# Graph network layer: rows fetched singly for a tile of every fifth chunk, and TensorE's edge loop written out

### What is the reference?

```python
def reference(x, src, dst, e, w1, b1, w2, b2, wg, bg, wu, bu):   # N = 6250 nodes x 128, E = 200000 edges x 64
    h = jnp.maximum(_layernorm(x, axis=-1), 0.0)
    msg_in = jnp.concatenate([h[src], h[dst], e], axis=-1)       # dst is sorted
    messages = jax.nn.silu(msg_in @ w1 + b1) @ w2 + b2
    messages = messages * jax.nn.sigmoid(msg_in @ wg + bg)
    agg = segment_sum(messages, dst, N)
    deg = segment_sum(ones(E), dst, N)
    agg = agg / jnp.maximum(deg, 1.0)[:, None]
    return x + jax.nn.silu(jnp.concatenate([h, agg], axis=-1) @ wu + bu)
```

### What does the change do?

A tile of single rows comes in every fifth chunk from chunk 9 on (38 tiles) and no longer in every seventh (28); ScalarE issues its half of the rows in two parts a half chunk, one ahead of the sigmoid and one behind it. TensorE's loop over pairs of chunks is written out, in the same order of products. The first half of the last chunk, all of it repeated edges, is left out, and the second half has three tiles. The own rows of the last six quads are made in the loop, after halves 80, 88, ... 120; before, one was made at the start of the loop and four at its end. In the first stage the table load for the square root comes ahead of the input, SyncE issues most of the loads of x, the first quad's products come before the second's transposes, and VectorE splits the biases and checks the windows ahead of the destination table. Bases of windows are read in groups of 16.

```diff
-SPAN = 7
-DIRECTS = CHUNKS // SPAN
+HALVES = 2 * CHUNKS - 1
+SPAN = 5
+DIRECTS = CHUNKS // SPAN - 1
...
-OWN_EARLY = QUADS - 5
-OWN_FILL = QUADS - 4
+OWN_EARLY = 7
+OWN_LATE = {80 + 8 * k: OWN_EARLY + k for k in range(QUADS - OWN_EARLY)}
+BASES = 16
...
 def direct_chunk(j):
 
-    return SPAN * j + SPAN - 1
+    return SPAN * j + 2 * SPAN - 1
+
+
+def half_of(p):
+
+    return (p // 2, p % 2) if p < HALVES - 1 else (CHUNKS - 1, 1)
...
+def half_tiles(p):
+
+    c, h = half_of(p)
     first = REPEATED // P if c == CHUNKS - 1 else 0
...
+    return [t for t in range(h * HALF, (h + 1) * HALF) if first <= t]
...
                 if QUAD * (q + 1) == STATS[1]:
                     deviation(1)
-                if q >= 1:
+                if q == 0:
+                    src_rows(0)
+                elif q >= 2:
                     src_rows(q - 1)
...
             bases(dve)
 
             dve.wait_ge(edge_w_in, W_EDGE)
+            split_biases(dve)
+            relative(dve)
+            check_windows(dve)
+            mark_repeated(dve)
             dve.wait_ge(h_tr, QUADS)
...
-                load_x(sp, 0)
+                load_x(sp, (0, 2) + tuple(range(4, QUADS)))
...
+                    def some_rows(p, part):
+                        j, step = p // (2 * SPAN), 2 * (p % (2 * SPAN)) + part
+                        if j < DIRECTS:
+                            fetch_rows(act, mybir.EngineType.Activation, ENGINE_ROWS, j, direct_share(step, 4 * SPAN),
+                                       nodes)
...
-                    for s in range(2 * CHUNKS):
-                        if s > 0:
-                            transposed(s - 1)
-                        sigmoids(s)
-                        if s == 0:
-                            own_rows(act, OWN_EARLY, OWN_FILL)
-                        for step in range(0 if s == 0 else s + 2, s + 3):
-                            fetch_rows(act, mybir.EngineType.Activation, ENGINE_ROWS, step, 2 * SPAN, nodes)
-                    transposed(2 * CHUNKS - 1)
+                    for p in range(HALVES):
+                        if p > 0:
+                            transposed(p - 1)
+                        if p - 1 in OWN_LATE:
+                            own_rows(act, OWN_LATE[p - 1], p % 2)
+                        some_rows(p, 0)
+                        sigmoids(p)
+                        some_rows(p, 1)
+                    transposed(HALVES - 1)
...
+                act.wait_ge(made, 3)
+                nc.scalar.activation(warm[:, :], ones[:, 0:1], ACT.Sqrt)
                 load_weights(act)
-                load_x(act, 1)
+                load_x(act, (1, 3))
...
-                    steps(0, True)
-                    with pe.Fori(1, PAIRS) as i:
-                        steps(i, False)
-
-                    s = 4 * PAIRS
-                    pe.wait_ge(a_done, s - 1)
-                    own_products(OWN_FILL)
-                    pe.wait_ge(msg_done, s - 2)
-                    transposes(s - 1, 3)
-                    add_messages(s - 2, CHUNKS - 1, 2, False)
-                    w2_products(s - 1, 3)
-                    own_products(OWN_FILL + 1)
-                    add_messages(s - 1, CHUNKS - 1, 3, False)
-                    pe.wait_ge(a_done, s)
-                    for q in range(OWN_FILL + 2, QUADS):
-                        own_products(q)
+                    z_products(0)
+                    z_products(1)
+                    pe.wait_ge(own_done, OWN_EARLY)
+                    for p in range(HALVES):
+                        transposes(p)
+                        if p > 0:
+                            add_messages(p - 1)
+                        w2_products(p)
+                        if p + 2 < HALVES:
+                            z_products(p + 2)
+                        if p in OWN_LATE:
+                            own_products(OWN_LATE[p], 1 - p % 2)
+                    add_messages(HALVES - 1)
```

More of the change, by code:

```diff
@@ L27 @@
 QUADS = -(-NTILES // QUAD)
+FLAG_AT = 4
 STATS = [0, 4, 12, 24, 36, NTILES]
-OWN_EARLY = QUADS - 5
-OWN_FILL = QUADS - 4
+OWN_EARLY = 7
+OWN_LATE = {80 + 8 * k: OWN_EARLY + k for k in range(QUADS - OWN_EARLY)}
+BASES = 16
 DEGREES = [0, 2, 6, QUADS]
-assert CHUNKS % 2 == 0 and CHUNKS % SPAN == 0
+assert HALF * P <= REPEATED
 def node_start(t):
@@ L44, in direct_chunk, with halves_through, fetched_by_row, gathered_tiles @@
 def direct_chunk(j):
-    return SPAN * j + SPAN - 1
-def gathered_tiles(c, h):
-    first = REPEATED // P if c == CHUNKS - 1 else 0
[L52 to L58, removed]
+    return SPAN * j + 2 * SPAN - 1
+def half_of(p):
+    return (p // 2, p % 2) if p < HALVES - 1 else (CHUNKS - 1, 1)
+def halves_through(c):
+    return min(2 * c + 2, HALVES)
+def half_tiles(p):
+    c, h = half_of(p)
+    first = REPEATED // P if c == CHUNKS - 1 else 0
+    return [t for t in range(h * HALF, (h + 1) * HALF) if first <= t]
+def fetched_by_row(p):
+    c, h = half_of(p)
+    return h == 1 and c in DIRECT_OF
+DIRECT_OF = {direct_chunk(j): j for j in range(DIRECTS)}
+def gathered_tiles(p):
+    return half_tiles(p)[:-1] if fetched_by_row(p) else half_tiles(p)
+def rows_gathered(p):
+    c, h = half_of(p)
+    return 16 * sum(len(gathered_tiles(k)) for k in range(HALVES)
+                    if half_of(k)[0] % RING == c % RING and half_of(k)[1] == h and k <= p)
 def direct_share(step, steps):
@@ L111, in gnn_program @@
         row_f = sb("row_f", [P, 1])
+        warm = sb("warm", [P, 1])
         idx = sb("idx", [P, CHUNKS * TILES], i32)
@@ L189, in all_stored, with load_x @@
                 eng.wait_ge(stored[k], 16 * len(range(k, QUADS, 4)))
-        def load_x(eng, turn):
-            for q in range(turn, QUADS, 2):
+        def load_x(eng, quads):
+            for q in quads:
                 t0 = QUAD * q
@@ L326, in nodes_act, with own_rows @@
                 nc.scalar.memzero(sums[:, k, :]).then_inc(zeroed, 1)
[L327 to L341, removed]
+            nc.scalar.activation(warm[:, :], ones[:, 0:1], ACT.Sigmoid)
+            for q in range(OWN_EARLY):
+                own_rows(act, q, q % 2)
+        def own_rows(act, q, bank):
+            w = len(quad_tiles(q)) * D
+            act.wait_ge(own_up, q + 1)
+            nc.scalar.copy(own[:, QUAD * q:QUAD * q + w // D, :].rearrange("p t d -> p (t d)"), mp[bank][:, 0:w]) \
+                .then_inc(own_done, 1)
         def nodes_dve(dve):
@@ L435, in products, with count_outside @@
                 last.then_inc(done, 1)
+            def count_outside():
+                pe.wait_ge(windows_checked, 1)
+                nc.tensor.matmul(sp_[0:1, 0:1], outside[:, 0:1], ones[:, 0:1], start=True, stop=False)
+                nc.tensor.matmul(sp_[0:1, 0:1], outside[:, 1:2], ones[:, 0:1], start=False, stop=True) \
+                    .then_inc(outside_sum, 1)
             def src_products(q):
@@ L466, in nodes_pe @@
                 products(q, bank, 1, tab_dst)
[L467 to L470, removed]
+                if q == FLAG_AT:
+                    count_outside()
             pe.wait_ge(edge_w_in, W_EDGE)
@@ L496, in gnn_program @@
         opened = sem("opened")
-        direct_in = [sem(f"direct_in{k}") for k in range(4)]
+        direct_in = [sem(f"direct_in{k}") for k in range(8)]
         read_up = sem("read_up")
@@ L641, in store_out, with fetch_rows, window_bases @@
                 sp.wait_ge(out_stored[k], 16 * len(range(k, QUADS, 4)))
[L643 to L649, removed]
+        def fetch_rows(eng, kind, row0, j, rows, nodes):
+            if rows.start == 0 and j >= 2:
                 eng.wait_ge(z_sum, 2 * direct_chunk(j - 2) + 2)
-            for r in direct_share(step, steps):
-                r += row0
+            for r in range(row0 + rows.start, row0 + rows.stop):
                 if r % 16 == 0:
                     _, nodes[:] = nc.values_load_multi_w_load_instructions(
-                        direct_idx[4 * j + r // 32:4 * j + r // 32 + 1, r % 32:r % 32 + 16], engines=(kind,), min_val=0,
+                        direct_idx[2 * j + r // 64:2 * j + r // 64 + 1, r % 64:r % 64 + 16], engines=(kind,), min_val=0,
                         max_val=N - 1, skip_runtime_bounds_check_because="indices of rows of x")
                 eng.dma_start(direct[j % 2][r:r + 1, :], src_table[ds(nodes[r % 16], 1), :]) \
-                    .then_inc(direct_in[j % 4], 16)
+                    .then_inc(direct_in[j % 8], 16)
+        def window_bases(c, kind):
+            return list(nc.values_load_multi_w_load_instructions(
+                base_i[0:1, c:min(c + BASES, CHUNKS)], engines=(kind,), min_val=0, max_val=LAST_BASE,
+                skip_runtime_bounds_check_because="clipped where they are made")[1])
         with nc.Block() as block:
@@ L678, in load @@
                         load_edges(c, c % 2)
[L679 to L685, removed]
+                        load_window(bases_[c % BASES], c % 2)
+                    all_stored(sp, src_stored)
```

(172 more changed lines are left out.)

134 lines of the change are left out of this document (44 added, 90 removed).

### What does the profiler show before the change?

How to read it: one execution, slowest core, us unless ns; L and a number is a source line. 1 busy time by engine, 2 the same in 40 slices (tenths; PEclk the granted TensorE clock), 3 DMA queues, 4 the chain that set the end, 5 groups by cost and what they waited for, 6 DMA issues and landing times.

```text
span 2027.8 us, 46968 instructions
## 1 busy us (share of the span) xinstructions
PE 1830.0 (90%) x12291; PEld 1651.0 (81%) x12291; DVE 1517.2 (75%) x2418; ACT 668.1 (33%) x846; POOL 1472.6 (73%) x1562
## 2 busy tenths in 40 slices
PE   7699999999989998888999999899898889898897
PEld 6589998888888888777888888788787888788787
DVE  6578887777777777777787777777777777777775
ACT  5233333333333333333333333333333333333333
POOL 0767777777777777777777777777777777777773
PEclk8899999999999999999999999999999999999999
DMA  8767777666666666666666666666667666666662
GB/s 266 228 155 178 176 177 170 166 165 166 169 172 168 161 170 166 171 168 167 169 165 167 167 170 170 167 165 167 168 162 171 173 164 167 164 169 170 168 163 80
DMA packets 155409, 343.88 MB, mean 170 GB/s; under 512 B 38598, under 2 KB 80644, under 8 KB 155236
## 3 DMA queue, kind: packets, MB, share of 16 engines
q0 software_dynamic: 73680, 201.29, 39.4%
q1 hardware_dynamic: 74532, 137.44, 26.0%
q10 hardware_dynamic: 7024, 3.68, 0.8%
HBM read 326.25 MB, written 16.00 MB: 169 GB/s over the span
## 4 chain that ended last, share of the span: by engine, by line
POOL 49%; PE 19%; issue 17%; DMA 8%; DVE 5%; ACTq 1%; ACT 0%; POOLq 0%; DVEq 0%
POOL gath L718 48%; DMA gath<-src_table,idx 8%; PE zp L956 6%; PE mp L965 3%; PE sum_p L978 3%; DVE zp L833 2%; PE mp L945 2%; PE zp L432 1%; PE mp L426 1%; DVE lhs L808 1%; DVE acts L846 1%; POOL gath L626 1%; PE sum_p L982 0%; PE mp L481 0%; ACTq L195 0%
## 5 line engine op out<-in xcount | busy, mean ns | idle before, releaser
L718 POOL DMA_INDIRECT gath<-src_table,idx x1535 | 1454.8, 948 | 523.2 <-issue 447.1
L956 PE MATMUL zp<-rhs,lhs 128*128 128x256 f32 x3136 | 756.5, 385 | 3.5 <-issue 3.5
L833 DVE TENSOR_TENSOR zp<-zp,gath 128x1024 f32<-128x1024 f32 x392 | 474.5, 1211 | 259.8 <-DMA gath<-src_table,idx 205.4
L956 PEld LDWEIGHTS zp<-rhs,lhs 128*128 128x128 f32 x3136 | 578.7, 195 | 68.4 <-issue 3.6
L762 ACT COPY aT<-mp 128x512 f32<-128x512 f32 x392 | 229.4, 585 | 1044.4 <-PE mp L945 1023.0
L769 ACT ACTIVATE sig<-zp 128x1024 f32<-128x1024 f32 x392 | 401.9, 1025 | 236.6 <-DVE zp L833 232.1
L965 PEld LDWEIGHTS mp<-w_square,aT 128*128 128x128 f32 x3136 | 433.1, 200 | 11.4
L965 PE MATMUL mp<-w_square,aT 128*128 128x128 f32 x3136 | 431.7, 283 | 0.0
L978 PE MATMUL sum_p<-hot,msgs 128*128 128x64 f32 x3136 | 400.2, 271 | 0.0
L945 PE MATMUL mp<-ident,acts 128*128 128x128 f32 x1568 | 247.4, 281 | 157.7 <-DVE acts L846 157.5
L978 PEld LDWEIGHTS sum_p<-hot,msgs 128*128 128x128 f32 x3136 | 387.9, 195 | 0.0
(11 more groups left out here) (91 smaller groups left out, 336.3 us busy)
## 6 DMA issues: line engine op xcount, KB each, us to landing
lhs<-in_dst_rows SPq DMA_DIRECT2D x196, 256.0 KB
lhs<-in_e_ch SPq DMA_DIRECT2D x196, 256.0 KB
direct<-src_table SPq DMA_DIRECT2D x1792, 1.0 KB
direct<-src_table ACTq DMA_DIRECT2D x1792, 1.0 KB
gath<-src_table,idx POOLq DMA_INDIRECT x1535
rhs<-dst_table SPq DMA_DIRECT2D x196, 64.0 KB
src_table<-gath SPq DMA_DIRECT2D x12, 512.0 KB, 3.3
dst_table<-sig SPq DMA_DIRECT2D x6, 512.0 KB, 4.6
```

The source lines that it names most:

```text
L718: return pool.indirect_dma_start(out=to, out_offset=None, in_=table[:, :], in_offset=bass.IndirectOffsetOnAxis(ap=index, axis=0))
L833: last = nc.vector.tensor_tensor(z[:, 0:tiles, :], z[:, 0:tiles, :], gath[c % RING][:, b * HALF:b * HALF + tiles, :], ALU.add)
L956: last = nc.tensor.matmul(zp[b][:, t * 2 * D:(t + 1) * 2 * D], lhs[k][:, e0:e0 + P], rhs[k][:, :], start=(t % 2 == 0), stop=True, skip_gro ...
```

### What were the times without the change?

| | before |
|---|---|
| median of three runs | 2026.82 us (2025.53 to 2028.63) |
| profiled execution: time, span | 2029.59 us, 2027.8 us |
| TensorE (PE) busy | 1830.0 us, 90% |
| VectorE (DVE) busy | 1517.2 us, 75% |
| GpSimd (POOL) busy | 1472.6 us, 73% |
| ScalarE (ACT) busy | 668.1 us, 33% |
| gathers | 1535 of 948 ns, 523.2 us idle before them, 447.1 us of it "issue" |
| DMA issues of single rows | 1792 by SyncE, 1792 by ScalarE |
| granted TensorE clock, mean | 0.969 |

### What happened to the run time?

The edit saved 1.2% of the run time.

The changed kernel takes 2002.15 us (median of four runs, 1999.48 to 2008.77), the kernel before 2026.51 us on the same chip: a ratio of 0.9883, interval 0.9858 to 0.9909, 24.4 us less. The forecast was 2003 us. The profiled execution is the slowest of the four, 2008.77 us with a span of 2006.7 us, 21.1 us under the span before.

What follows compares the result with a forecast made beforehand. GpSimd was taken to bound the kernel from first to last gather; 12.5 (gathers) + 2 (start) + 2 (early waiting) + 7 (end) = 23.5 us off 2026.8 gave 2003 us, range 1996 to 2014.

Steps and rivals of the forecast that it cites:

- each gather less is worth 1.252 us: GpSimd's gathers, first to last: 0.947 us busy plus 0.305 us issue each; 10 fewer take 12.5 us off.
- The rival, that TensorE's written-out loop brought the gain: 28-tile run's alternative: written-out loop, new start and end bring the gain, time stays near 2002 us; no chance given.
- the early waiting of GpSimd: Early edge loop: z products start some 6 us earlier, so 2 us of about 6 us real waiting goes.
- the start: Before the first gather: ScalarE's table load moves ahead of the input, giving about 2 us; first gather near 50.3 us.
- the end: Last gather to last sums: without repeated half and own rows, 12 to 13 us, so 7 us less.
- moved work: Own rows in the loop and TensorE's written-out code go into TensorE's 9% of idle time.
- the way to the slower side: Rows ahead of each sigmoid, or fetching TensorE's code, make half chunks 5.0 us: about 2065 us; slower overall 0.07.

### Why was the prediction right, and where two of its terms were wrong?

**Right: GpSimd bounds the kernel, and each gather less is worth 1.252 us.** The main cause of the gain is that the changed kernel makes 1525 gathers and not 1535, 12.5 us by that price, about half of the 24.4 us measured. With 28 tiles by rows instead of 38 and all else of the change kept, the kernel took 2015.21 us against 2002.15, so 13.1 us come with the ten gathers; those four runs lie 7.3 us apart, and from first to last gather the traces show 12.4 us between kernels whose gathers are equally long. In the windows from 1000 and from 1500 us of all seven traces there are 320 or 321 gathers in 400 us, whatever the other engines do. The rival, that TensorE's written-out loop brought the gain, falls with the same run: it had that loop, and lost about half of the gain. The other way round, the kernel before with 39 tiles by rows and ScalarE's first bunch of rows spread took 2013.12 us against 2028.49: 15.4 us, where 11 gathers are 13.8 us and shorter waits at the start 1.3.

**Too small: the early waiting of GpSimd.** The prediction had the size of GpSimd's real waiting right, about 6 us in the whole loop; the trace has 6.5. It expected 2 us of it to go, and all of it went. The step that failed was to set this share without looking where the waiting lay: it was two waits, 2.28 and 4.78 us, at 96 and 111 us, and the rest of the row's 24.4 us are waits of 0.3 us, no longer than the issue. Both stood at the loop's slow start. TensorE's first z products came at 90.8 us, the sigmoid's table was loaded at 95.5 us, and behind the first sigmoid ScalarE issued 14 rows, so that its first copy came 5 us late while GpSimd's ring of four chunks was full. In the changed kernel the z products start at 85.0 us (the 6 us that the prediction named), the table is loaded at 59.7 us and ScalarE issues three or four rows at a time; no gap between gathers over 0.32 us is left. That the first gather is later there is not the reason: the ring is full at 95.2 us, before at 94.3, but the first half is added by 89.9 us. That the bunch matters was shown by making it longer and then shorter: the kernel before with 39 tiles, hence 19 rows behind the first sigmoid, waited 11.36 us at that place and took 2020.08 us; with 6 rows there it waited 3.05 us and took 2013.12. The earlier z products and the earlier table load were not tried by themselves.

**Wrong in sign: the start.** The prediction gave it 2 us, from moving ScalarE's table load ahead of the input, and put the first gather at 50.3 us. ScalarE's first deviation did come at 5.4 us instead of 8.9, though not by the table load alone: before, ScalarE issued six loads of x until 7.5 us ahead of it, and with the table load moved but those loads put back on ScalarE the deviation came at 9.8 us. The first gather came at 54.9 us instead of 52.3, and between 54.1 and 54.9 in four traces with the new start. The step that failed was to carry a gain of the first quad on to the thirteenth. From 20 to 30 us the mean share of the DMA engines is 1.07 in both kernels, and what then held ScalarE was the store of a quad of the source table, whose staging buffer it had to refill: staged by 12.8 us, issued at 20.09 us, as soon as SyncE had issued its loads, and waited for until 31.28, 5.74 us of ScalarE's idle time. From there the copies stayed late: the last store of the source table was issued at 48.51 us instead of 45.97, which is nearly the whole delay of the first gather, since both kernels then took 6.3 to 6.4 us to it. Sending the loads of x from SyncE and ScalarE in turn, as before, cut ScalarE's wait to 2.61 us and brought the last store back to 46.56, but left the time at 2002.26 us and the first gather at 54.5, 8.0 us behind that store. The Trainium skill, in "DMA: Bandwidth & Descriptors", section "Issuing engines are not separate DMA queues", says that DMAs initiated by the scalar, sync or gpsimd engine run on the same 16 DMA engines and interleave; that run is in line with it, since another issuer changed the first gather by 0.4 us, but as it moved the first deviation too it is no proof. Why the last store took longer there stays open.

**About right: the end.** The prediction counted 7 us less between the last gather and the last sums, because the repeated half and the own rows were gone from there. The profiled run shows 5.8 us (19.72 to 13.96), and the kernel that differs from it only in the loads of x shows 6.9 (12.8). With the repeated half put back into the changed kernel the stretch took 17.7 us and the time was 2008.63 us, so most of this term is that half. The stretch varies by itself, though: with 28 tiles by rows and the same last halves it was 10.8 us. The own rows were not tried by themselves.

**Right: moved work is free, and the way to the slower side was not taken.** The prediction put the own rows and TensorE's longer code into TensorE's idle time; they show up in no wait of GpSimd. Its way to a slower kernel, about 2065 us, was that rows issued ahead of the sigmoid bring a half chunk to 5.0 us, so that the consumers set the pace. The effect is there: VectorE waits 93.0 us for sigmoids where it waited 1.1. But its wait for gathers fell from 205.4 to 120.3 us, so a half chunk is still ready within the gathers' pace, 1909.2 us over 391 half chunks or 4.9 us. One figure of the prediction is a little high: at 30 products a half chunk, 286 products in 40 us are 4.2 us and not 4.3; nothing hangs on it.

**The sum.** The prediction had 12.5 + 2 + 2 + 7 = 23.5 us. The profiled run of the changed kernel, the slowest of its four, shows 18.9 us less from first to last gather, 5.8 less to the last sums, 2.6 more at the start and 1.0 more behind the last sums, 21.1 us in all; by the medians it is 24.4. The 18.9 us hold the 12.5 us of gathers, the 6.5 us of waits and 1.6 us that the prediction did not have, since the first gather itself took 2.71 us before and 1.13 us after (why, is not known), less about 1.4 us because the other gathers were 1 ns longer on average in this run. That the total came out so near is partly luck: the early waiting was 4.5 us too small and the start 4.6 us too good, and the two cancel.

### What carries over to other kernels?

Where one engine issues back to back, count what it issues: each item less is worth its whole period, and time lost on engines that wait for it costs nothing until their slack is gone. A mean or a total of waits hides a start: look up the longest single wait and where it lies, since a full ring there costs its producer for good. Before crediting a gain at the first tile of a stage, look whether a later tile waits for something else, here for a store that stood behind loads on its issuer's list.

### What did the runs show of the hardware beside this?

A single row costs its issuer the same in a short run and in a long one. ScalarE took 1.02 us for three rows in the changed kernel and 1.78 us for five in the kernel before, 0.38 us for each row more, and in the bunch of 19 rows (9.34 us) successive rows start 0.39 us apart as a rule. What makes the bunch longer is above all one gap: the 16th row starts at 103.62 us and the 17th at 105.44, and there the kernel reads the next 16 indices of rows into registers.

A nanosecond or two in each gather are worth some microseconds: the slowest run of the changed kernel has a mean of 947.5 ns for a gather behind the first one and 1909.2 us from first to last, the kernel with the loads of x in turn 945.5 ns and 1905.9 us. That is 3.3 us of the 6.5 us between the two spans; the rest lies ahead of the first gather and behind the last.
